# A gather-free segment sum by one-hot matmuls: five of twenty tiles kept in float32

### What does this kernel compute?

```python
msg = gate * h[dst] * (cw * mj)[:, None]
agg = jax.ops.segment_sum(msg, src, num_segments=N)
tot = jax.ops.segment_sum(mj, src, num_segments=N)
agg = agg / jnp.clip(tot, 1e-08, None)[:, None]
```

### What does the change do?

A unit's first three quarters, 15 tiles, go on as before, in three bfloat16 parts. The other 5 tiles are no longer split: their float32 rows are multiplied (49 columns) by float32 one-hots, which ACT writes, and are added to the first 49 of the 147 columns. DVE's two subtractions cover 15 tiles and its one-hots 15 in place of 14; ACT makes 5 in place of 6. In the second unit of a bucket the float32 tiles come first. Each buffer holds 3 x 15 + 5 tiles where it held 3 x 20.

```diff
-    WIDE = 14
+    WIDE = HT // 2 * TILES - TILES
...
-    hot_last = sb("hot_last", [P, RING, UNIT - WIDE, P], BF16)
+    hot_last = sb("hot_last", [P, RING, UNIT - WIDE, P])
     unit_keys = sb("unit_keys", [P, RING, WIDE], BF16)
-    parts_in = sb("parts_in", [P, RING, 3, UNIT, MW])
+    parts_in = sb("parts_in", [P, RING, 3 * WIDE + TILES, MW])
...
-                sp.dma_start(parts_in[:, u % RING, 0, n * TILES:(n + 1) * TILES, :].rearrange("p t f -> p (t f)"),
+                at = n * TILES if n < HT // 2 - 1 else 3 * WIDE
+                sp.dma_start(parts_in[:, u % RING, at:at + TILES, :].rearrange("p t f -> p (t f)"),
...
-            for i in range(UNIT):
-                part = parts_in[:, u % RING, :, i, :].bitcast(BF16).rearrange("p k (f two) -> p k f two", two=2)
-                m = t.matmul(ps_row[:, j % 2, 0:3 * (H + 1)].rearrange("p (k f) -> p k f", k=3),
-                             hot_nodes[:, u % RING, :, i] if i < WIDE else hot_last[:, u % RING, i - WIDE, :], part[:, :, 0:H + 1, 1], start=(s == 0 and i == 0),
-                             stop=(s == 1 and i == UNIT - 1))
+            single, thirds = list(range(WIDE, UNIT)), list(range(WIDE))
+            order = thirds + single if s == 0 else single + thirds
+            for i in order:
+                if i < WIDE:
+                    part = parts_in[:, u % RING, 0:3 * WIDE, :].rearrange("p (k t) f -> p k t f", k=3)[:, :, i, :].bitcast(
+                        BF16).rearrange("p k (f two) -> p k f two", two=2)
+                    m = t.matmul(ps_row[:, j % 2, 0:3 * (H + 1)].rearrange("p (k f) -> p k f", k=3),
+                                 hot_nodes[:, u % RING, :, i], part[:, :, 0:H + 1, 1],
+                                 start=(s == 0 and i == 0), stop=(s == 1 and i == WIDE - 1))
+                else:
+                    m = t.matmul(ps_row[:, j % 2, 0:H + 1], hot_last[:, u % RING, i - WIDE, :],
+                                 parts_in[:, u % RING, 2 * WIDE + i, 0:H + 1], start=False, stop=False)
...
-            a.activation(unit_keys[:, u % RING, :], parts_in[:, u % RING, 0, 0:WIDE, MW - 1], ACT.Copy
+            a.activation(unit_keys[:, u % RING, :], parts_in[:, u % RING, 0:WIDE, MW - 1], ACT.Copy
...
-                                 bias=parts_in[:, u % RING, 0, i, MW - 1:MW], scale=-1.0)
+                                 bias=parts_in[:, u % RING, 2 * WIDE + i, MW - 1:MW], scale=-1.0)
...
-            whole, rest, low = (parts_in[:, u % RING, k, :, :].rearrange("p t f -> p (t f)") for k in range(3))
+            whole, rest, low = (parts_in[:, u % RING, k * WIDE:k * WIDE + WIDE, :].rearrange("p t f -> p (t f)")
+                                for k in range(3))
```

### What did one profiled run look like?

The page is one execution under the profiler, slowest core; times in us unless marked ns, Lnnn a source line. Parts: engine busy times, 40 slices in busy tenths (PEclk is TensorE's granted clock), DMA queues, the critical chain, the costliest instruction groups (busy, mean ns, idle before and its releaser), DMA issues. The chain is left out here.

```text
span 3619.0 us, 81958 instructions
## 1 busy us (share of the span) xinstructions
PE 2719.4 (75%) x18617; PEld 1866.1 (52%) x18617; DVE 2612.4 (72%) x9603; ACT 2105.2 (58%) x5074; POOL 1649.2 (46%) x1677
## 2 busy tenths in 40 slices
PE   0140488788888887878888878885766199999999
PEld 0020366555566655556566555554655066666666
DVE  0281699999999999999999999997999821111111
ACT  0000488888888888888888888887888100000000
POOL 0060477777777777777777777772000000000000
PEclk9965799999999999999999999996567599999999
DMA  5757344444444454444554445544555176666765
GB/s 82 265 153 280 97 119 119 121 121 117 116 120 119 121 121 120 113 121 118 121 121 119 118 117 117 121 112 119 150 150 152 56 313 241 265 267 252 283 240 206
DMA packets 484201, 559.26 MB, mean 155 GB/s; under 512 B 257984, under 2 KB 469105, under 8 KB 471184
## 3 DMA queue, kind: packets, MB, share of 16 engines
q1 hardware_dynamic: 361995, 416.54, 40.2%
q10 hardware_dynamic: 68261, 93.53, 7.1%
q0 software_dynamic: 53856, 48.03, 4.6%
HBM read 414.16 MB, written 143.70 MB: 154 GB/s over the span
## 5 line engine op out<-in xcount | busy, mean ns | idle before, releaser
L741 POOL DMA_INDIRECT msg_tab<-msg,target x1600 | 1566.5, 979 | 507.5 <-issue 358.6
L807 PE MATMUL ps_rows<-window,dst_t 128*128 128x168 bf16 x4800 | 479.7, 261 | 278.3 <-DVE msg L1058 277.8
L1785 PE MATMUL ps_prop<-chunk,y_parts 125*96 125x504 fp8e4 (+1 forms) x3000 | 622.4, 367 | 0.0
L911 ACT ACTIVATE gate<-ps_gate,adapt_cw,edge_cols 125x48 f32<-125x48 f32 x1600 | 515.7, 399 | 111.4 <-DVE adapt_cw L1094 92.0
L807 PEld LDWEIGHTS ps_rows<-window,dst_t 128*128 128x128 bf16 x4800 | 401.5, 108 | 329.9 <-DVE msg L1058 326.5
L1082 DVE TENSOR_SCALAR code_hot<-code_iota,code_in 128x400 bf16<-128x400 f16 x1800 | 516.6, 322 | 0.0
L1785 PEld LDWEIGHTS ps_prop<-chunk,y_parts 125*96 125x96 f16 x3000 | 361.2, 123 | 237.2
L1088 DVE SCALAR_TENSOR_TENSOR junk_z<-free_idx,ztype,ps_rows 125x119 bf16<-125x119 f32 x1600 | 459.6, 333 | 0.2 <-DVE ztype L1070 0.2
L1813 DVE TENSOR_TENSOR t<-ps_node,yn 125x192 f32<-125x192 f32 (+1 forms) x65 | 22.7, 350 | 586.4 <-PE ps_node L1763 586.4
L1797 ACT ACTIVATE sums_t<-ps_prop 96x500 f32<-96x500 f32 (+1 forms) x65 | 36.9, 567 | 697.2 <-PE ps_prop L1785 697.2
L933 ACT ACTIVATE off_code<-code_iota,code_in 128x400 bf16<-128x400 f16 x600 | 340.4, 667 | 146.5 <-DVE hi_in L766 146.5
(11 more groups left out here) (223 smaller groups left out, 4213.7 us busy)
## 6 DMA issues: line engine op xcount, KB each, us to landing
chunk<-counts SPq DMA_DIRECT2D x55, 3150.0 KB, 10.4
dst_keys<-dst_rows SPq DMA_DIRECT2D x200, 250.0 KB
parts_in<-msg_tab SPq DMA_DIRECT2D x400, 125.0 KB, 2.2
msg_tab<-zeros ACTq DMA_DIRECT2D x40, 1225.0 KB, 25.1
hi_keys<-hi_rows SPq DMA_DIRECT2D x200, 244.1 KB
counts<-slab ACTq DMA_DIRECT2D x200, 200.0 KB
attr<-in_edge_attr_dram SPq DMA_DIRECT2D x200, 156.2 KB
msg_tab<-msg,target POOLq DMA_INDIRECT x1600
```

The source lines that it names most:

```text
L741: p.indirect_dma_start(msg_tab[i], bass.IndirectOffsetOnAxis(ap=target[:, par, i:i + 1], axis=0), msg[:, par, i, :], None).then_inc(scatte ...
L807: m = t.matmul(ps_row[:, g, GW * (i % RB):GW * (i % RB + 1)], dst_t[:, par, TE * i:TE * i + P], window[:, par, k, :], start=(k == 0), stop ...
L911: m = a.activation(gate[:, par, i, 0:H], ps_gate[0:TE, H * i:H * i + H], ACT.Identity, bias=adapt_cw[:, par, i:i + 1], scale=cw_c[:, bass. ...
L1785: m = t.matmul(ps[0:2 * H, n % BANKS, 0:w], y_parts[:, s % 2, j, :], source[:, :, j, :], start=(j == 0), stop=(j == LO - 1))
```

### How long did it take before?

| | before |
|---|---|
| time, median of 3 runs | 3618.09 us (3615.92 to 3622.46) |
| profiled execution: time, span | 3621.94 us, 3619.0 us |
| DVE, PE, ACT busy over the span | 2612.4, 2719.4, 2105.2 us |
| mean granted TensorE clock over the span | 0.895 |

### What happened to the run time?

New time over old: 1.0044, so close to no change.

| | before | after |
|---|---|---|
| time, median of 8 runs | 3617.13 us (3615.41 to 3622.74) | 3633.96 us (3626.4 to 3642.14) |
| ratio after/before, 95% interval | | 1.0044 (1.0034 to 1.0054) |
| last sum, first subtraction to last collect | 344.1 us | 364.6 us |
| pace, first to last subtraction over 99 | 3.42 us a unit | 3.61 us a unit |
| granted clock over the last sum | 0.65 | 0.75 |

The kernel is 17 us slower. The propagation behind the last sum is unchanged (its large matmuls are busy for 622.4 us in both traces). The last sum is 20.5 us longer in the profiled executions; their spans differ by 15 us, because the edge loop ahead of it ended 5.5 us earlier in this one.

What follows compares the result with a forecast made beforehand. DVE was taken to bound the last sum, 337 us for 100 units; a mixture near 3.1 us a unit gains 27 us, the shorter loop a few more: 3618 - 30 = 3588 us, range 3568 to 3645.

Steps and rivals of the forecast that it cites:

- What bounds the stage: Last sum: DVE bounds it, busy 49.35 and 49.09 of 50 us, about 3.37 us a unit; PE and ACT have slack.
- DVE's saving: Last sum: two subtractions lose 0.26 us each, one-hots gain 0.07 us; DVE loses 0.45 us, to about 2.92 us a unit.
- PE's work: Last sum, bfloat16 and float32 matmuls: about 3.8 us a unit at half clock, about 2.0 us at full clock.
- a mixture near 3.1 us: Last sum: pace a unit expected between PE's half-clock work and full clock; 27 us gained from 337.
- The step that failed: Last sum: PE takes back only some of DVE's gain, leaving near 3.1 us a unit, 27 us gained from 337.
- the shorter loop of load, split and matmul that three buffers must hide: Last sum, three buffers: a shorter loop gives a few us more on top of the 27 us gained.
- The clock: Last sum: a PE that never idles should be granted more than the half level, hence a mixture near 3.1 us a unit.
- The first: One-hots, odd rows of 15: one bfloat16 element a cycle, comparison about 2.1 us, kernel about 3665 us; slower overall 0.25.
- The second rival: Last sum: PE held at half clock gives nearly the same as about 3665 us; no own chance, slower overall 0.25.

Runs made afterwards that it cites:

- the float32 work alone: Changed kernel with DVE's subtractions over all 20 tiles as before, float32 one-hots and matmuls kept: 3669.51 us, ratio to before 1.0146.
- DVE's saving alone: Changed kernel with the five tiles' one-hots in bfloat16 and only their rows' upper bfloat16 part multiplied: 3593.17 us, ratio to before 0.9929.

### Why was the prediction wrong?

The prediction was 3588 us, faster, in a range of 3568 to 3645; measured were 3634 us, slower by 0.44% (interval 0.34 to 0.54%). The time lies in the range, but the direction was wrong, and that it does is no credit to the sum: its upper part stood for rivals that did not come, or came only in part.

- **What bounds the stage: right for before.** DVE was busy for 48 to 49.4 of 50 us in the stage's windows.
- **DVE's saving: right but a little large.** I took 0.26 us off each subtraction (measured 1.193 to 0.936 us) and 0.07 us for 15 one-hot tiles in place of 14; they took 0.135 us more (1.084 to 1.219 us), so 0.38 us a unit and not 0.45.
- **PE's work: each size a little low, the mean right.** I took 3.8 us a unit at half clock and 2.0 us at full; measured were 4.18 and 2.40 us. I took a mixture near 3.1 us, and PE was busy for 306.6 us, 3.07 us a unit; that this met is in part luck, as both sizes were 0.4 us low. So PE's work at the clock that it got would have fitted under the old pace of 3.42 us; the pace was 3.61 us all the same.
- **The step that failed: that PE's longer turn would be hidden as long as PE's mean pace kept up with DVE's, and that three buffers would even help, by a shorter loop.** The loop got longer. A buffer goes through load, split, wait, PE's turn, and back; over three buffers the pace is a third of that, and no engine has to be full. From the start and end times of all units in the traces (medians; the load from PE's last matmul on a buffer to ACT's start on it; PE's turn at either level of the clock is the 10th and 90th percentile):

```
                         before         after
load (4 issues, landing) 3.83           3.86   us
split by DVE             3.30           2.93
until PE starts          0.15           0.26
PE, full / half clock    1.64 / 2.66    2.40 / 4.18
a third of the sum       2.97 / 3.31    3.15 / 3.74
DVE's own pace           3.33           2.95
measured pace            3.42           3.61
```

Before, the loop fitted DVE's 3.33 us even at half clock, barely; with all its waits the pace was 3.42 us. After, DVE could go at 2.95 us, but the loop can't, at either level. 0.37 us were taken from one leg and 0.8 to 1.5 us added to another. In means over the units, PE's turn grew from 2.32 to 3.13 us and the wait for PE from 0.20 to 0.55, the split fell from 3.30 to 2.92, and load and wait for DVE together fell from 4.45 to 4.21. That makes 10.3 us a turn of the loop before and 10.8 after, and a third of the rise is the 0.19 us a unit by which the pace got worse. The load's 3.9 us, the longest leg at full clock, stood nowhere in my sum, though the sum spoke of "the shorter loop of load, split and matmul that three buffers must hide". DVE's own pace is read from its start times where it isn't idle: 2569.80 to 2576.47 us for two units before; with a fourth buffer, 2.95 us a unit, after.

- **What shows it, and the main cause.** The main cause of the slower time is PE's longer turn on a buffer, in a loop over three buffers that had no room left. With a fourth buffer and the same work on every engine the kernel took 3570.6 us, 63 us less than the changed kernel and 46 us less than before; DVE's waits for loads between the units went from 60.7 to 0.7 us and it ran at its own pace, 2.95 us a unit. With the float32 work alone the kernel took 3669.5 us, 53 us over before; with DVE's saving alone 3593.2 us, 23 us under it.
- **The clock: the direction right; what it does in the loop was missed.** I expected that a PE that idles less would be granted more. Over the stage the grant rose from 0.65 to 0.75. But it comes in stretches: 33 of the 100 turns of PE ran at the full level, 27 at the half level, and the others had part of each. Three units whose buffer went through a turn at the half level took 3.90 us each, and 3.45 us each where the turn was at the full level. The clock swings, as windows of the changed kernel show (PE, PEld, DVE, ACT, POOL busy; granted clock; DMA share; GB/s):

```profile
2550.00:2560.00 10.00, 6.76 (x64) 6.32 (x63) 9.03 (x11) 7.93 (x23) 0.00 (x0) 0.81 0.59 165
2560.00:2570.00 10.00, 10.00 (x64) 10.00 (x62) 7.34 (x10) 5.42 (x15) 0.00 (x0) 0.50 0.42 114
2570.00:2580.00 10.00, 9.36 (x71) 9.27 (x72) 7.66 (x9) 6.63 (x20) 0.00 (x0) 0.67 0.50 134
2580.00:2590.00 10.00, 8.27 (x82) 7.88 (x80) 9.03 (x11) 7.58 (x22) 0.00 (x0) 0.83 0.62 169
```

After a stretch with gaps (PE busy for 6.8 of 10 us) the clock is at its half level of 1.2 GHz for a whole window, PE is full, buffers come back late and DVE drops to 7.3 of 10 us; then the clock returns, PE catches up, and idles again. With three buffers the engines wait for each other in such bouts; with four, PE's waits were 0.8 us at most and the clock stayed whole (1.00). The Trainium skill, in "TensorE: Matmul & The Clock Gate", section "HAM oscillation — how this bites in real kernels", tells of a matmul kernel whose waits for DMA bring the clock down to half again and again; this trace agrees, with its swings between 0.50 and 0.83. How much of PE's longer turn the half level makes can be bounded. With five more matmuls a unit that only kept PE busy the stage's grant rose to 0.89, and the kernel took 3622.3 us, still over before (3614.9 us there). Where the turns of PE in a row all ran at the full level in that kernel, the pace was 3.26 us a unit, near the 3.15 of the table. That is under before's 3.42 and over the 2.95 of four buffers. So the loop over three buffers kept the gain from being whole at any clock, and it was the turns at the half level that made a small gain a loss. This last is an estimate from paces; no run held the clock whole with three buffers.
- **The rivals I named.** The first, that DVE handles one bfloat16 element a cycle in odd rows of one-hots, did not come: the comparison of 1920 took 1.22 us, not 2.1. In the Trainium skill, "Vector Engine (DVE) Microarchitecture Reference", section 5.1, a pair of elements may span two rows of odd length where an operation has two 16-bit sources; the 1.22 us agree. The second rival, PE held at half clock, came for part of the turns only.
- **What stays open:** how the fourth buffer's 63 us divide between the room in the loop and the clock that came with it. The paces give an estimate: from 3.61 to 3.15 or 3.26 us a unit for the clock and from there to 2.95 for the room, so 0.5 to 0.7 of it for the clock. What the matmuls that only kept PE busy brought in time, net of their own cost, was 6 to 12 us. A fourth buffer for the kernel before was not run; its DVE idled for only 6.8 us between the units, so it could have brought little there.

### What carries over to other kernels?

Work taken from a full engine and given to one with slack is free only if the loop over the buffers allows it. Add up one buffer's legs (issue and landing of its load, each engine's turn, waits between them), divide by the number of buffers, and compare with the busiest engine's pace, at both levels of the clock; here 9.5 us at the full level and 11.2 us at the half level over three buffers, 3.15 and 3.74 us a unit, against 2.95 us. That the mean work of each engine fits under the pace is not enough. Where the profile after shows no engine full and waits for loads at a lower transfer rate than before, look for buffers, not for bandwidth.

### What did the runs show of the hardware that was not expected?

- PE did more and the kernel got no slower: five more matmuls a unit, whose results nothing reads, raised the stage's granted clock from 0.75 to 0.89, and the time went from 3634.0 to 3622.3 us. The ratios to before are 1.0044 and 1.0027, with intervals that overlap.
- With a fourth buffer the clock stayed at 1.00 with PE busy for 41 of 50 us, while with three buffers it was 0.69 to 0.77 at 41 to 44 of 50 us: the busy share alone does not tell the grant. The length of PE's waits differs (0.8 us at most against 2.4 us).
- The bfloat16 comparison grew from 1.084 us for 14 tiles in a row to 1.219 us for 15, 0.135 us for 128 elements a partition more. Whether rows of odd length cost the extra was not tried apart.
